# A fused attention and mixture-of-experts kernel: residual of the output joined on TensorE, batch 6 with slots of its own, expert loads placed one by one

**Profile.** How to read it: one execution, slowest core, us unless ns; L and a number is a source line. 1 busy time by engine, 2 the same in 40 slices (tenths; PEclk the granted TensorE clock), 3 DMA queues, 4 the chain that set the end, 5 groups by cost and what they waited for, 6 DMA issues and landing times.

```text
span 1726.6 us, 22306 instructions
## 1 busy us (share of the span) xinstructions
PE 1516.2 (88%) x7299; PEld 1122.8 (65%) x7307; DVE 1383.0 (80%) x2241; ACT 1136.6 (66%) x2069; POOL 1152.6 (67%) x1267
## 2 busy tenths in 40 slices
PE   5887877798978897899999999999999999979996
PEld 3464555566646664667676767677767776747896
DVE  7798979997999899979898889889888998324421
ACT  3589955785688658765887678767886578122442
POOL 1498946757876787779768976898689858301322
PEclk8898999898989998899999999999999999989998
DMA  7200130002101210123323232323132212752431
GB/s 218 68 4 4 24 101 19 25 22 59 31 25 28 55 29 25 31 68 95 95 62 77 71 98 53 86 71 95 41 101 53 75 30 65 223 188 86 99 50 22
DMA packets 97223, 115.26 MB, mean 67 GB/s; under 512 B 17840, under 2 KB 74168, under 8 KB 96964
## 3 DMA queue, kind: packets, MB, share of 16 engines
q1 hardware_dynamic: 85348, 100.32, 19.9%
q0 software_dynamic: 11760, 13.52, 5.1%
HBM read 75.48 MB, written 19.58 MB: 55 GB/s over the span
## 4 chain that ended last, share of the span: by engine, by line
PE 35%; DVE 25%; ACT 16%; POOL 12%; issue 7%; DMA 2%; SPq 2%; POOLq 0%; DVEq 0%
DVE R L1499 7%; DVE ZB L1503 6%; PE PS L2370 4%; POOL ZB L778 3%; PE PS L2247 3%; PE PS L2223 3%; PE PS L1945 3%; DVE ZB L1495 3%; ACT ZB L1075 3%; PE PS L1995 3%; DVE R L1455 2%; ACT R L1081 2%; PE PS L2321 2%; DVE R L1491 2%; ACT ZB L1078 2%
## 5 line engine op out<-in xcount | busy, mean ns | idle before, releaser
L1499 DVE MAX8 R<-ZB 128x8 f32<-128x1024 f32 x384 | 470.9, 1226 | 10.3
L1503 DVE MATCH_REPLACE8 ZB<-R,ZB 128x1024 f32<-128x1024 f32 x256 | 309.4, 1209 | 0.0
L1945 PE MATMUL PS<-R 128*128 128x256 f32 x1048 | 279.6, 398 | 14.8 <-ACT R L1078 11.3
L778 POOL TENSOR_TENSOR ZB<-ZB 128x1024 f32<-128x1024 f32 x95 | 230.1, 2422 | 87.2 <-ACT ZB L1075 87.1
L1078 ACT ACTIVATE R<-PS 128x512 f32<-128x512 f32 (+6 forms) x404 | 172.6, 464 | 143.2 <-PE PS L2185 30.3
L1945 PEld LDWEIGHTS PS<-R 128*128 128x128 f32 x1048 | 199.3, 199 | 62.9 <-issue 17.7
L780 POOL TENSOR_TENSOR ZB<-ZB 128x1024 f32<-128x1024 f32 x95 | 224.2, 2360 | 7.4
L1491 DVE MAX8 R<-PS 128x8 f32<-128x1024 f32 x128 | 156.0, 1219 | 28.9 <-PE PS L1968 28.9
L1075 ACT ACTIVATE R<-R 128x32 f32<-128x32 f32 (+2 forms) x356 | 96.9, 273 | 100.1 <-DVE R L1511 29.9
L1495 DVE MATCH_REPLACE8 ZB<-R,PS 128x1024 f32<-128x1024 f32 x128 | 155.5, 1215 | 0.0
L1075 ACT ACTIVATE ZB<-ZB,R 128x1024 f32<-128x1024 f32 x128 | 147.1, 1149 | 4.2
(11 more groups left out here) (284 smaller groups left out, 3170.4 us busy)
## 6 DMA issues: line engine op xcount, KB each, us to landing
ZR<-ZR SPq DMA_DIRECT2D x96, 128.0 KB
ZB<-in_L_ffn_rt_gate SPq DMA_DIRECT2D x21, 512.0 KB, 4.1
ZB<-in_L_ffn_rt_up SPq DMA_DIRECT2D x21, 512.0 KB, 4.9
ZB<-in_L_ffn_rt_down SPq DMA_DIRECT2D x21, 512.0 KB, 6.1
R<-in_x SPq DMA_DIRECT2D x16, 512.0 KB, 4.2
ZB<-in_ctx SPq DMA_DIRECT2D x8, 768.0 KB, 4.9
R<-xs_d SPq DMA_DIRECT2D x39, 128.5 KB, 2.1
out<-R SPq DMA_DIRECT2D x32, 128.0 KB, 2.5
```

Source lines behind the costliest of these rows:

```text
L778: pool.tensor_tensor(e, e, w, ALU.mult).then_inc(s.g_att, 1)
L1499: vec.max(ml[:, 8 * r:8 * r + 8], w).then_inc(s_tk[n % 2], 1)
L1503: vec.match_replace(w, ml[:, 8 * r:8 * r + 8], w, NEG).then_inc(s_tk[n % 2], 1)
L1945: pe.matmul(q_bank(*key)[:, 0:256], ident, warm, start=True, stop=True)
```

**Old kernel.**

| what | value |
|---|---|
| time, median of 3 (lowest to highest) | 1727.35 us (1720.44 to 1732.33) |
| profiled execution: time, span | 1728.4 us, 1726.6 us |
| mean granted TensorE clock | 0.952 |
| busy share of PE, DVE, ACT, POOL | 88%, 80%, 66%, 67% |
| chain that ended last: PE, DVE, ACT, POOL | 35%, 25%, 16%, 12% |

**Computes.**

```python
def _L0_xattn_ref(...):
    Q = (x_text @ Wq)...; K = (x_vision @ Wk)...; scores = Q K^T / sqrt(32)      # 16 x 128 queries, 4 heads
    topv, topi = jax.lax.top_k(scores, 32); probs = softmax(topv); attn_mean = attn.mean(axis=1)
    c_t = attn_mean @ V
    x = layernorm(x_text) * (1 + mod_gate * scale_in) + mod_gate * shift_in       # c_t @ W_film_in
    y = s4d(x)                                                                   # by a Fourier transform
    y = y * (1 + mod_gate * scale_out) + mod_gate * shift_out                     # c_t @ W_film_out
    xt = x_text + y
    h = gelu(layernorm(xt) @ W1 + b1) @ W2 + b2
    return layernorm(xt + h)

def _L0_ffn_ref(x):
    top_id = argmax(x @ gate_w); score = sigmoid(max(x @ gate_w))
    routed = swiglu(x * score, expert top_id)           # 8 experts, 512 wide
    shared = swiglu(x, sh_gate, sh_up, sh_down)
    return shared + routed

x = x + tanh(g_xattn) * _L0_xattn_ref(layernorm(x), ...)
x = x + tanh(g_ffn) * _L0_ffn_ref(layernorm(x))
```

**Modification.** The order tables get a third row, so that batch 6 has slots of its own, and all tables hold new numbers. The residual `x1` no longer goes to the output by a store of SyncE that a GpSimd DMA then adds to (32 of each): it is added by one identity matmul to the shared expert's product in PSUM, and SyncE stores the sum once. For batches 6 and 7 the shared expert's gate times up is multiplied by VectorE straight from PSUM instead of by GpSimd after a ScalarE copy. Four small scalings of a weight row move from VectorE to ScalarE. Each expert load has a slot of its own.

```diff
+def row_of(b):
+    return max(b - B + 3, 0)
...
-SP_TILE = ((138.3, 111.6, -100.9), (-1505.2, 112.6, 126.5), (139.1, 49.2, -191.3), (104.3, -142.5, 35.8), (-520.9, 139.9,
-          90.4), (12, -361.4, -797.8), (32.7, 14.8, -70.2), (-24.5, 111, 55.5), (-463.6, 109.8, 92.7))
...
-FILL_POST = ((0, 0, 0, 1, 0, 0, 0, 0, 0, 0, 0, 0, 0, 0, 0, 1, 2, 0, 0, 0, 0, 0, 0, 0, 0, 0, 0, 0, 1, 0, 2, 0, 0, 0, 0, 2, 0,
-          1, 3, 0, 0, 0, 0, 0, 0), (0, 0, 0, 0, 0, 0, 0, 0, 0, 0, 0, 0, 0, 0, 8, 0, 0, 0, 0, 0, 0, 0, 0, 0, 0, 0, 0, 0, 0, 0,
-          0, 0, 0, 0, 0, 0, 0, 0, 0, 0, 0, 5, 0, 0, 0))
...
+SP_EXPERT = (166, 95.1, 84.6, 113.1, -37.6, 166.9, 145.4, 158.8)
...
+SP_POST = (292.1, 277.9, 92)
+SP_STORE = ((407.6, 267.7, 255.7, 105.8), (294.4, -53.2, 144, -124.5), (167, -168.9, 27.5, -58.3))
+SP_TILE = ((278.1, 23.1, -238.3), (-1494.2, 286.8, 282.8), (280.3, 288.7, -153.7), (281.9, -110.2, 293.6), (-337.8, 257.5,
+          172.1), (164.4, -573.5, -1190.3), (-227.8, 166.6, 166.6), (5.6, 41.6, 118.5), (-685.1, 136.2, 142.8))
...
+DVE_SHUP = ((208.7, 107.8, 221.4, -184.7), (125.3, -538.8, 72.5, -135.4))
+POOL_SHUP = (223.1, -306.8, 228.8, -2148.8)
...
+FILL_POST = ((0, 0, 0, 0, 2, 0, 0, 0, 0, 0, 0, 0, 0, 0, 3, 1, 2, 0, 0, 0, 0, 0, 0, 0, 0, 1, 0, 0, 1, 0, 0, 0, 0, 0, 0, 2, 0,
+          0, 0, 3, 0, 0, 0, 0, 0), (0, 0, 0, 0, 2, 1, 0, 2, 0, 0, 0, 0, 0, 0, 4, 0, 0, 0, 2, 0, 0, 0, 1, 0, 0, 0, 0, 1, 3, 0,
+          0, 0, 1, 0, 0, 0, 3, 0, 0, 0, 0, 0, 0, 0, 0), (0, 0, 0, 0, 0, 0, 0, 0, 0, 0, 0, 0, 0, 0, 9, 0, 2, 0, 0, 0, 0, 0, 0,
+          0, 0, 0, 0, 0, 0, 0, 0, 0, 0, 0, 0, 0, 0, 0, 0, 0, 0, 2, 1, 5, 5))
...
             def post():
                 for b in range(B):
-                    yield post_at(b) + SP_POST[b == B - 1][0]
+                    yield post_at(b) + SP_POST[row_of(b)]
                     on.wait_ge(s.g_sd, b + 1)
                     sp.dma_start(u, xr[b]).then_inc(s.xr_in, 16)
                     for i in range(4):
-                        yield post_at(b) + SP_POST[b == B - 1][1 + i]
+                        yield post_at(b) + SP_STORE[max(b - B + 3, 0)][i]
                         r = (4 * b + i) * 128
-                        on.wait_ge(s.g_z, 4 * b + i + 1)
-                        sp.dma_start(out[r:r + 128, :], x1[:, i, :]).then_inc(s_res[i], 16)
+                        on.wait_ge(*q_done("post", b, SH_DOWN + i))
+                        sp.dma_start(out[r:r + 128, :], xt[:, i, :]).then_inc(s_acc[i], 16)
...
             def routed():
-                yield post_at(B - 1) + 12
-                on.wait_ge(s.v_tk0, 8 * PASS * B)
-                on.wait_ge(s.v_tk1, 8 * PASS * B)
-                on.wait_ge(s.v_last, 2)
-                on.wait_ge(*q_run("finish", 4 * B - 1, 3))
-                for e in range(2, E):
-                    expert(e)
-                yield post_at(B - 1) + 51
+                for k in range(6):
+                    yield post_at(B - 1) + SP_EXPERT[k]
+                    on.wait_ge(s.v_tk0, 8 * PASS * B)
+                    on.wait_ge(s.v_tk1, 8 * PASS * B)
+                    on.wait_ge(s.v_last, 2)
+                    on.wait_ge(*q_run("finish", 4 * B - 1, 3))
+                    expert(2 + k)
+                yield post_at(B - 1) + SP_EXPERT[6]
                 on.wait_ge(*q_run("post", B - 1, FILM_OUT + 3))
                 on.wait_ge(*q_run("post", B - 1, INV + 1))
                 expert(1)
-                yield post_at(B - 1) + 114
+                yield post_at(B - 1) + SP_EXPERT[7]
                 on.wait_ge(*q_run("tile", FULL - 1, T_DOWN))
                 expert(0)
...
-                    for i in range(4):
-                        yield at + POOL_SH[0][i]
-                        r = (4 * b + i) * 128
-                        on.wait_ge(*q_done("post", b, SH_DOWN + i))
-                        on.wait_ge(s_res[i], 16 * b + 16)
-                        pool.dma_start(out[r:r + 128, :], xt[:, i, :], accum_op=ALU.add).then_inc(s_acc[i], 16)
...
             def shared():
-                for b in range(B):
+                for b in range(B - 2):
                     for k in range(4):
-                        yield post_at(b) + POOL_SHUP[b == B - 1][k]
+                        yield post_at(b) + POOL_SHUP[k]
                         use = SHARED + 4 * (k // 2) + k % 2
                         on.wait_ge(*q_done("post", b, use))
                         on.wait_ge(*q_done("post", b, use + 2))
...
+                on.wait_ge(s.ld_wb, 32)
+                for half in range(2):
+                    lo = half * 512
+                    affine(wvf2[64:65, lo:lo + 256], wvf2[64:65, lo:lo + 256], bias=1.0, scale=mgc[64:65, :]).then_inc(s.a_wb, 1)
+                    copy(wvf2[64:65, lo + 256:lo + 512], wvf2[64:65, lo + 256:lo + 512], scale=mgc[64:65, :]).then_inc(s.a_wb, 1)
...
             def shared():
-                for b in range(B):
+                for b in range(B - 2):
                     for k in range(4):
-                        yield post_at(b) + ACT_SHUP[b == B - 1][k]
+                        yield post_at(b) + ACT_SHUP[k]
                         use = SHARED + 4 * (k // 2) + k % 2 + 2
...
+            def shared():
+                for b in (B - 2, B - 1):
+                    for k in range(4):
+                        yield post_at(b) + DVE_SHUP[b == B - 1][k]
+                        use = SHARED + 4 * (k // 2) + k % 2
+                        on.wait_ge(*q_done("post", b, use))
+                        on.wait_ge(*q_run("post", b, use + 2))
+                        TT(big[:, k, :], big[:, k, :], q_bank("post", b, use + 2), ALU.mult).then_inc(q_sem("post", b, use + 2), 1)
+
...
                     for i in range(4):
-                        yield at + POST_AT[b == B - 1][SH_DOWN + i]
-                        keep_warm(FILL_POST[b == B - 1][SH_DOWN + i], ("post", b, SH_DOWN + i))
-                        on.wait_ge(s.g_sh, 4 * b + 4)
+                        yield at + POST_AT[row_of(b)][SH_DOWN + i]
+                        keep_warm(FILL_POST[row_of(b)][SH_DOWN + i], ("post", b, SH_DOWN + i))
+                        if b < B - 2:
+                            on.wait_ge(s.g_sh, 4 * b + 4)
+                        else:
+                            for k in (2, 3, 6, 7):
+                                on.wait_ge(*q_done("post", b, SHARED + k))
                         on.wait_ge(s.a_w, 5)
                         on.wait_ge(*q_free("post", b, SH_DOWN + i))
                         for k in range(4):
-                            ins = pe.matmul(q_bank("post", b, SH_DOWN + i)[:, 0:256], big[:, k, i * 128:(i + 1) * 128], shd[:, k, :], start=k == 0, stop=k == 3)
-                        ins.then_inc(s.p_q, 1)
+                            pe.matmul(q_bank("post", b, SH_DOWN + i)[:, 0:256], big[:, k, i * 128:(i + 1) * 128], shd[:, k, :], start=k == 0, stop=False)
+                        on.wait_ge(s.g_z, 4 * b + i + 1)
+                        pe.matmul(q_bank("post", b, SH_DOWN + i)[:, 0:256], ident, x1[:, i, :], start=False, stop=True).then_inc(s.p_q, 1)
...
```

More of the change, by code:

```diff
@@ L142 @@
[L142 to L168, removed]
@@ L248 @@
-FILL_TILE = ((0, 3, 1, 0), (0, 0, 0, 1), (6, 1, 4, 2), (0, 0, 1, 4), (0, 0, 2, 0), (0, 0, 0, 0), (0, 0, 0, 1), (0, 0, 0, 1),
-          (0, 0, 0, 2))
+POOL_FILM_IN = ((122.4, -880.6, 15.8, 96.3), (118.7, -480, 23.3, -86.7), (-309.3, -652, -402.7, 99.1))
+POOL_FOLD = ((-5370.8,), (-5365.3,), (-1378.7,))
+POOL_SPECTRUM = ((130.4, -327, 95.5, 21.3), (131.4, -412.8, 50.2, -192.6), (72.9, -141.4, -790.5, -646.9))
+POOL_INV = ((133.5, 94.6), (85.7, 133.7), (127, 121.3))
+POOL_FILM_OUT = ((-1.8, -1135.2, -661.1, -1196.5), (116.5, -960.9, -485.5, -1413.4), (30.3, -115.2, -182.4, -588.7))
@@ new lines @@
+POOL_ROOT = ((135.3, 166.7, 179.2), (138, 173.3, 183.9), (41.9, 114.1, 65.5))
+POOL_RESIDUAL = ((141.3, -19.6, -751.9, -179.2), (154.5, -119, -1005.1, -39.3), (-203.7, 134.9, -261.3, -103.3))
+POOL_OUT = ((-3920.3, -1402.4, -1395.2, -1927.3), (-4112.1, -1687.9, -1303.2, -2279.2), (-1035.6, -458.3, -104, -271.7))
+POOL_ROUTE = ((211.5, 116, -718.2), (219.6, 94.1, -540.7), (135.4, 148.5, 38.9))
+POOL_PREP = (83.9, 94.3)
+POOL_LOW = (129.5, 98.7, 123.9)
+ACT_FILM_IN = ((46.5, -260.6, -405.5, -120.2), (39.4, -120.1, -65.6, -93.8), (-23.2, -497.2, 31.1, -313.4))
@@ new lines @@
+ACT_INV = ((68.3, -299.9), (66.7, -174.4), (48.4, -137.9))
+ACT_FILM_OUT = ((72.9, -235.7, -136.8, 58.6), (68.6, -639.5, -13.5, -156.7), (41.9, 23.9, -91.8, 42.1))
+ACT_ROOT = ((80.5, -393, 145.2), (78.7, -840.2, 141.2), (63, -3656.4, 103.1))
+ACT_NORM = ((84, 146.6), (90.2, 151.3), (-574.9, 50.3))
+ACT_TURN = ((92.1, -677.8), (-53.8, -128.5), (-3095.8, -177.3))
+ACT_UP = ((100.2, -110.3, -199.3, -3.4, -56.9, -73.3, 105.5, -208.8), (97.6, -75.6, -184.1, -7.6, -217.8, -213.1, 106.6,
+          -430.8), (-33.8, 72.8, -1031, -746.2, -55.5, -366.2, -247.7, -930.1))
@@ new lines @@
+ACT_DOWN = ((117.8, 61.2, 11.1, 119.6), (109.7, 69.6, 122.4, 81.7), (13.1, -263.3, 107.4, -198.8))
```

(124 more changed lines are left out.)

186 lines of the change are left out of this document (59 added, 127 removed), and 23 rows, old and new, of tables (DVE_TOP, POST_AT).

**Forecast.** It took VectorE's top-k to set the pace until about 1450 us, though not alone, and PE to bound the tail. Terms: 3 + 3 + 7 + 3 - 9 - 14 - 5 = -12 us, from 1727 to 1715 us; range 1688 to 1746.

**Effect.** The edit hardly moved the run time (-0.3%).

The kernel after takes 1718.94 us (median; 1713.82 to 1725.45), the kernel before, timed beside it, 1723.78 us (1719.33 to 1732.33). The ratio is 0.997, with a 95% interval of 0.9957 to 0.9982: faster by about 5 us. The profiled execution took 1724.28 us with a span of 1721.7 us.

What follows compares the result with a forecast made beforehand.

Steps and rivals of the forecast that it cites:

- 19 us of relief: VectorE's waits: 14 us taken back from waits for GpSimd's adds and about 5 us from its other waits.
- 10 us were counted for the residual: PE, identity matmuls: 3 us in batch 7's tail and 7 us in the seven earlier batches, of 24 us in all.
- The 9.2 us that TensorE stood for a tile's tokens: Tail: the first tile's tokens, fetched behind eighteen expert loads, get a slot ahead of them; 9.2 us gone.
- The keep-warm matmuls, counted at half their 6.1 us: Batch 7, ahead of shared down products: 13 instead of 5; half counted, 3 us, as the tokens' round trip may hide the rest.
- The residual's 3 us in the tail and 7 us in the middle: PE: four matmuls per batch, 3.0 us; batch 7 in full, a third of the earlier batches' 21 us.
- the way to 1748 us: Other side: PE bounds the middle, new order relieves nothing, 24 us residual plus 6 keep-warm land, 9 won; slower had 0.20.
- The 14 us from GpSimd's relief: 700 to 1450 us: GpSimd loses 32 accumulating DMAs and eight products; half of VectorE's 27.2 us wait for its adds returns.
- The 5 us from VectorE's other waits: VectorE: about 5 us taken back from waits other than for GpSimd, of which the score matmuls' alone is 11.5 us.
- its 3 us for the shared products of batch 6: VectorE pays about 3 us for the products of batch 6, an estimate.

**Why the prediction came out near, and where its steps missed.**

The forecast was 1715 us, 12 us faster, in a range of 1688 to 1746; measured were 1718.9 us against 1723.8, a ratio of 0.997 (0.9957 to 0.9982), some 5 us faster. The direction was right and the size too large. The case that was given the highest chance (0.42), faster by over 1%, did not come; a change within 1% had 0.38. The main cause of the measured outcome: the tail, from VectorE's last score maximum to the end, gained 10.7 us by an earlier fetch of one tile's tokens and gave 9.5 us back in the same tail, so that its 277.3 us became 276.0. That the total came out near is in part luck: 19 us of relief were counted that did not come, 10 us were counted for the residual where 2 to 3.5 were paid, and the range was 58 us wide.

- **The 9.2 us that TensorE stood for a tile's tokens, counted as gone: right, and a little low.** The stretch from the last maximum to the transposes of batch 7 shrank from 134.5 to 123.8 us. The kernel before with nothing but its expert loads moved behind that fetch (one number) had 123.4 us there and took 1713.95 us against 1723.44, ratio 0.9923 (0.9895 to 0.9951): that one part, alone, is worth more than the whole change. The idle time also cost clock: the granted clock was 0.62 in the 9.1 us of it and 0.69 in the 5.4 us behind, where sixteen matmul records took 4.99 us and take 3.62 without the wait. From 1513 to 1522 us it was 0.50 of full speed, the lower of its two levels (1.2 GHz). The Trainium skill, TensorE: Matmul & The Clock Gate (What's actually happening), has it that "the default state is throttled, and activity releases the throttle"; the trace agrees. The prediction named the first tile; it was the second of the four.

- **The keep-warm matmuls, counted at half their 6.1 us: the step that failed.** It named the right place, the round trip of the last tokens, but took it for cover, and did not ask how long it would be in the new order. From the transposes to the first gate matmul of the last tiles it was 30.3 us before and 38.3 after, a loss of 8.0 us where the forecast had 3 for these matmuls and 3 for the residual's. The new order puts the matmul that counts the tokens behind all eight shared products (20.4 us behind the transposes, 11.8 before); padding stores and token loads follow on it, and the token loads start 33.3 us behind the transposes instead of 25.3. Taking out all thirteen keep-warm matmuls, 9.9 us of TensorE's time, left the time where it was (1718.39 us, ratio 0.9967 against 0.997), with TensorE waiting 5.1 us for the tokens. With the count and VectorE's table of the last tiles moved ahead as well, the kernel took 1713.68 us (ratio 0.9936, 0.9912 to 0.996), the stretch was 35.5 us, and the tokens were loaded 23.3 us behind the transposes. So chains of nearly one length, TensorE's work and the round trip, end in that matmul: shortening TensorE's alone showed nothing. Shortening the round trip alone was not tried. The 35.5 us win back only 2.8 of the 8.0; there the last to end is a third chain, ScalarE's copy of the tile's weights (1.9 us), which the new order puts behind its copies of the four shared down products and for which TensorE waits 1.9 us (1.3 in the kernel after). What that place costs wasn't measured. On the times alone the gain over the kernel after isn't clear of both intervals; the traces carry the reading.

- **The residual's 3 us in the tail and 7 us in the middle: too high.** Without the identity matmul, and so without the residual in the output, the kernel took 1716.72 us (ratio 0.995, 0.992 to 0.9979): 24 us of TensorE work are worth 2 to 3.5 us, at most 11 by the intervals. So TensorE, though busy 95% of the time from 900 to 1300 us, and there busier than VectorE (189 us of 200 against 176), had room for them. (The slices of the page before had been read as VectorE being the busiest up to slice 34; from about 700 us on it is TensorE.) With it falls the way to 1748 us that was named as the strongest on the other side, in which TensorE is the bound there.

- **The 14 us from GpSimd's relief: the other step that failed.** GpSimd is busy 39 us less (1152.6 to 1113.7), but VectorE's waits for its adds between 700 and 1450 us rose from 27.2 to 34.6 us. The likely reason, not shown by a run of its own: GpSimd is itself waiting ahead of those adds, for ScalarE's outputs (87.1 and 74.9 us of its idle time before, 75.8 and 71.8 after), and less of its other work does not end that wait. The residual's part put alone into the old order, with 28 us less on GpSimd, took 1744.33 us (ratio 1.012, 1.0093 to 1.0147); one wait of GpSimd of 14.6 us for stores that stood behind weight loads in SyncE's queue cost VectorE 10.2 us, and the rest of its waits for the adds stayed as they were (31.6 us against 30.5 from 300 to 1450 us). Why the accumulating DMAs were on GpSimd at all: the Trainium skill, DMA: Bandwidth & Descriptors (SWDGE vs HWDGE vs iDMA), allows accumulation during a DMA from GpSimd only, while a plain store may come from SyncE; in the kernel before each of 28 such instructions kept GpSimd 1.1 us, and no run here shows another engine accumulate.

- **The 5 us from VectorE's other waits, and its 3 us for the shared products of batch 6.** The wait on the score matmuls did fall, from 11.5 to 6.4 us, but that for the routing matmuls rose from 1.4 to 12.8, and all waits other than for GpSimd came to 47.9 us after 46.2: the 5 us did not come. The four products of batch 6 took 2.6 us, so that term was sized right.

- **The 1.5 us at the end of the tail** were in no term: in the 3.3 us ahead of the last tiles TensorE had only 1.0 us of work, its granted clock was 0.71 in the 5.2 us behind, and the first 32 gate and up records took 5.23 us instead of 3.74. Before, TensorE ran into them without a pause. The pause alone doesn't explain it: with count and table first and no keep-warm matmuls it was as long, the clock stayed at 1.00, and the 32 records took 3.84 us.

- **What stays open:** the 5 us less 1.3 of the tail leave about 4 us for everything ahead of it, and no wait in the traces answers to them. VectorE's work does in part: up to the last maximum it is busy 1284.1 and 1283.2 us in two traces with the old order and 1269.2 to 1271.3 in four with the new one, some 14 us less, while its idle time there did not fall (165.2 and 157.1 us against 166.7 to 176.5). The four scalings moved to ScalarE are 6.3 of the 14, and they stood ahead of the first maximum, which comes no earlier (67.7 to 70.1 us in either order). Executions of programs that are the same up to the tail reached the last maximum at 1449.3 and 1440.3 us, so one profile of each can't find 4 us there. Which of the new slots gives them wasn't separated, nor was the shared products' move to VectorE.

**What to carry to other kernels.**

When an idle gap is closed by order alone, look for the next event that the end hangs on and where the new order has put its first link: a matmul of 0.28 us placed behind 12 us of others held the last token loads back by 8 us, and with that mended the last stage still started late, by another copy whose place had changed. Try the one part that lies on the path by itself; here moving the expert loads, one number, gave 9 to 13 us where the full rewrite gave 5. A queue that serves loads and stores in program order, as SyncE's did here, makes every entry wait for the slowest condition ahead of it, so a store or a token fetch that somebody waits for belongs ahead of bulk loads that wait for a buffer.

**What the runs showed of the hardware that was not expected.**

A pause of TensorE can cost more than itself: 9.2 us of idle time took another 1.4 us by the clock, and behind 3.3 us that were mostly idle the next 32 records took 1.5 us longer (5.23 against 3.74 us); in another run a pause as long was followed by a clock of 1.00 and 3.84 us. And SyncE needed 26.5 us to issue eighteen loads of 512 KB (1482.9 to 1509.4 us in the kernel before, with single issues of up to 3.8 us, where the first took 0.4): the issue itself slows down once loads are under way, so that whatever stands behind a batch of loads in that queue starts late even when it is ready. It also lands late: the token load behind them took 8.6 us from issue to landing, where the quickest took 2.0.
